# First chunk of a state-space layer: the order of its chain, a shared convolution, and slice 0 of the step sizes on its own

## The diff under test

In the first chunk, GpSimd now adds the taps of channel slices 0 and 2 (with products made on ScalarE), and VectorE makes those of slices 1 and 3 with fused multiply-adds. GpSimd's reciprocal roots for the later tokens move behind its adds; VectorE's sums of squares of these tokens come behind its part of the convolution. Slice 0 of the step sizes is made, stored and read back on its own, and its product with u goes to another tile, so that it doesn't wait for the store; slices 1 to 3 follow, with a store of their own issued after the first eight read-backs. In the later chunks the step sizes' last operation is four operations of one slice each, in turns 42 to 45, instead of one in turn 42; their single store waits for all four.

```diff
...
@@ -160,6 +160,9 @@
         late_loads = [(x_tok[:, c * CT:(c + 1) * CT, :], x_dram[c]) for c in range(1, CHUNKS)]
         late_loads += [(out_wT[:], by_slice(io["out_wT"])), (w1T[:], by_slice(io["w1T"])), (w3T[:], by_slice(io["w3T"]))]
 
+        def du_of(S):
+            return v[:, S % EK, :] if S else cv[:, 0, :]
+
         def rows_of(a):
             return a.rearrange("(s p) t -> p s t", p=P)
 
@@ -182,9 +185,9 @@
                     for dst, src in loads:
                         sp.dma_start(dst, src).then_inc(s, 16)
 
-                def store_steps(k):
-                    sp.wait_ge(s_dt, k + 1)
-                    sp.dma_start(rows_of(steps_d)[:, :, k * CHUNK:(k + 1) * CHUNK], v[:]).then_inc(s_dtd, 16)
+                def store_steps(k, first=0, end=EK):
+                    sp.wait_ge(s_dt, k * EK + end)
+                    sp.dma_start(rows_of(steps_d)[:, first:end, k * CHUNK:(k + 1) * CHUNK], v[:, first:end, :]).then_inc(s_dtd, 16)
 
                 def load_rows(src, dst, K):
                     k, s, i, j = K // GROUPS_A, K % GROUPS_A // PER_SLICE, K % PER_SLICE // 4, K % 4
@@ -193,15 +196,20 @@
                     return sp.dma_start(dst, channels)
 
                 def load_steps(K):
-                    if K % GROUPS_A == 0:
-                        sp.wait_ge(s_dtd, 16 * (K // GROUPS_A + 1))
+                    if K == PER_SLICE:
+                        sp.wait_ge(s_dtd, 32)
+                    elif K % GROUPS_A == 0 and K:
+                        sp.wait_ge(s_dtd, 16 * (K // GROUPS_A + 2))
                     if K >= DECAYS:
                         sp.wait_ge(s_scan, K - DECAYS + 1)
                     load_rows(steps_d, decay[:, K % DECAYS, :], K).then_inc(s_dtr[K % DECAYS], 16)
 
-                store_steps(0)
+                store_steps(0, 0, 1)
+                sp.wait_ge(s_dtd, 16)
                 for K in range(ALL):
                     k, at = K // GROUPS_A, K % GROUPS_A
+                    if K == DECAYS:
+                        store_steps(0, 1, EK)
                     if k + 1 < CHUNKS and at == 50:
                         store_steps(k + 1)
                     load_steps(K)
@@ -226,16 +234,17 @@
 
                 def step_times_u(S):
                     c, s = S // EK, S % EK
-                    pool.wait_ge(s_dt, c + 1)
-                    pool.wait_ge(s_xc, (c + 1) * EK)
-                    pool.wait_ge(s_dtd, 16 * (c + 1))
-                    pool.tensor_tensor(v[:, s, :], v[:, s, :], xc[:, c % 2, s, :], ALU.mult).then_inc(s_du, 1)
+                    pool.wait_ge(s_dt, S + 1)
+                    pool.wait_ge(s_xc, S + 1)
+                    if S:
+                        pool.wait_ge(s_dtd, 16 * (c + 2))
+                    pool.tensor_tensor(du_of(S), v[:, s, :], xc[:, c % 2, s, :], ALU.mult).then_inc(s_du, 1)
 
                 def rest_of_du(S):
                     pool.wait_ge(s_uhi, S + 1)
                     if S >= 2:
                         pool.wait_ge(s_uf, PER_SLICE // 2 * (S - 1))
-                    pool.tensor_tensor(du_lo[:, S % 2, :], v[:, S % EK, :], du_hi[:, S % 2, :].bitcast(F32), ALU.subtract).then_inc(s_ulo, 1)
+                    pool.tensor_tensor(du_lo[:, S % 2, :], du_of(S), du_hi[:, S % 2, :].bitcast(F32), ALU.subtract).then_inc(s_ulo, 1)
 
                 def add_tap(k, e, tap):
                     M = (k * EK + e) * (TAPS - 1) + tap
@@ -244,6 +253,14 @@
                     if tap:
                         pool.wait_ge(s_conv, M)
                     pool.tensor_tensor(cv[:, e, :], cv[:, e, :], taps[:, M % 2, :], ALU.add).then_inc(s_conv, 1)
+
+                def first_taps(n):
+                    e = 2 * (n // 3)
+                    pool.wait_ge(s_cv0, e + 1)
+                    pool.wait_ge(s_tap, 2 * n + 2)
+                    if n:
+                        pool.wait_ge(s_conv, 2 * n)
+                    pool.tensor_tensor(cv[:, e, :], cv[:, e, :], taps[:, n % 2, :], ALU.add).then_inc(s_conv, 2)
 
                 def root(k, layer):
                     n = k * 2 + layer
@@ -264,14 +281,13 @@
                 pool.memset(gather[:], 0.0).then_inc(s_const, 1)
                 pool.wait_ge(s_half, 1)
                 mean_roots(0)
+                for n in range(2 * (TAPS - 1)):
+                    first_taps(n)
                 mean_roots(1)
-                for e in range(EK):
-                    for tap in range(TAPS - 1):
-                        add_tap(0, e, tap)
-                for s in range(EK):
+                step_times_u(0)
+                rest_of_du(0)
+                for s in range(1, EK):
                     step_times_u(s)
-                    if s == 0:
-                        rest_of_du(0)
 
                 def turn(c):
                     pre = c + 1 < CHUNKS
@@ -327,7 +343,8 @@
                     if e == 0:
                         act.wait_ge(s_tail, k + 1)
                         if k:
-                            act.wait_ge(s_dt, k)
+                            act.wait_ge(s_dt, k * EK)
+                            act.wait_ge(s_ulo, 1)
                     act.activation(x_hist[:, e, TAPS - 1:], banks[:, bank, :], ACT.Copy)
                     act.activation(cv[:, e, :], banks[:, bank, :], ACT.Identity, scale=conv[:, e, TAPS - 1:TAPS], bias=vecs[:, 0, e:e + 1]).then_inc(s_cv0, 1)
 
@@ -340,12 +357,24 @@
                         act.wait_ge(s_conv, M - 1)
                     act.activation(taps[:, M % 2, :], x_hist[:, e, tap:tap + CHUNK], ACT.Copy, scale=conv[:, e, tap:tap + 1]).then_inc(s_tap, 1)
 
+                def first_products(n):
+                    e, tap = 2 * (n // 3), n % 3
+                    act.wait_ge(s_cv0, e + 1)
+                    if n >= 2:
+                        act.wait_ge(s_conv, 2 * n - 2)
+                    act.activation(taps[:, n % 2, :], x_hist[:, e, tap:tap + CHUNK], ACT.Copy, scale=conv[:, e, tap:tap + 1]).then_inc(s_tap, 2)
+
                 def keep_history(k):
                     act.wait_ge(s_tap, (k + 1) * EK * (TAPS - 1))
+                    if k == 0:
+                        act.wait_ge(s_first, 2 * (TAPS - 1))
                     act.activation(x_hist[:, :, 0:TAPS - 1], x_hist[:, :, CHUNK:CHUNK + TAPS - 1], ACT.Copy).then_inc(s_tail, 1)
 
                 def inner(k, e):
-                    act.wait_ge(s_conv, (k * EK + e + 1) * (TAPS - 1))
+                    if k or e % 2 == 0:
+                        act.wait_ge(s_conv, (k * EK + e + 1) * (TAPS - 1) if k else 3 * e + 6)
+                    else:
+                        act.wait_ge(s_first, (e // 2 + 1) * (TAPS - 1))
                     if k >= 2 and e == 0:
                         act.wait_ge(s_skip, (k - 1) * EK)
                         act.wait_ge(s_du, (k - 1) * EK)
@@ -372,7 +401,7 @@
                 def steps(k):
                     act.wait_ge(s_repp, k * 2 + 2)
                     if k:
-                        act.wait_ge(s_dtd, 16 * k)
+                        act.wait_ge(s_dtd, 16 * (k + 1))
                         act.wait_ge(s_uhi, k * EK)
                         act.wait_ge(s_ulo, k * EK)
                     for e in range(EK):
@@ -385,17 +414,34 @@
                         act.wait_ge(s_xc, (k + 1) * EK)
                         act.activation(cv[:], v[:], ACT.Abs).then_inc(s_soft, 1)
                     if n == 1:
-                        act.wait_ge(s_soft, k * 3 + 1)
+                        act.wait_ge(s_soft, k * 3 + 5)
                         act.activation(cv[:], cv[:], ACT.Exp, scale=-1.0).then_inc(s_soft, 1)
                     if n == 2:
-                        act.wait_ge(s_soft, k * 3 + 2)
+                        act.wait_ge(s_soft, k * 3 + 6)
                         act.activation(cv[:], cv[:], ACT.Ln, bias=1.0).then_inc(s_soft, 1)
+
+                def first_steps(first, end):
+                    n = 3 if first else 0
+                    act.wait_ge(s_repp, 2)
+                    for e in range(first, end):
+                        i = act.activation(v[:, e, :], banks[:, PRE, :], ACT.Identity, scale=vecs[:, 1, e:e + 1], bias=vecs[:, 2, e:e + 1])
+                    i.then_inc(s_v if first else s_soft, 1)
+                    if first:
+                        act.wait_ge(s_v, 1)
+                    else:
+                        act.wait_ge(s_soft, 1)
+                    act.wait_ge(s_xc, EK)
+                    act.activation(cv[:, first:end, :], v[:, first:end, :], ACT.Abs).then_inc(s_soft, 1)
+                    act.wait_ge(s_soft, n + 2)
+                    act.activation(cv[:, first:end, :], cv[:, first:end, :], ACT.Exp, scale=-1.0).then_inc(s_soft, 1)
+                    act.wait_ge(s_soft, n + 3)
+                    act.activation(cv[:, first:end, :], cv[:, first:end, :], ACT.Ln, bias=1.0).then_inc(s_soft, 1)
 
                 def round_du(S):
                     act.wait_ge(s_du, S + 1)
                     if S >= 2:
                         act.wait_ge(s_uf, PER_SLICE // 2 * (S - 1))
```

(40 more changed lines are left out.)

## The computation

```python
xn = x * rsqrt(mean(x * x, -1) + EPS) * norm_w
x_inner, z = split(einsum('bld,ed->ble', xn, in_proj_w), 2, -1)
xc = silu(causal_depthwise_conv(x_inner, conv_w, taps=4) + conv_b)      # 512 channels
x_ssm = einsum('bld,ed->ble', xc, x_proj_w)                             # 16 B, 16 C, 1 dt
dt = softplus(x_ssm[..., -1:] * dt_w[:, 0] + dt_b)
def step(h, inp):                                                       # 2048 steps, state 512 x 16
    h = exp(dt_t[..., None] * A) * h + (dt_t * u_t)[..., None] * B_t[:, None, :]
    return h, sum(h * C_t[:, None, :], -1) + D_param * u_t
y = scan(step, 0, (dt, B, C, xc)) * silu(z)
x = layernorm(x + y @ out_proj_w.T + x)
# then gated MLP with Hadamard, attention, experts
```

## The kernel as it stood

| | |
|---|---|
| Median of three runs | 1706.15 us (1701.97 to 1707.42) |
| The profiled execution | 1702.97 us, span 1701.2 us |
| Busy in the span: TensorE, VectorE, ScalarE, GpSimd | 80%, 61%, 48%, 35% |
| First scan of the first chunk starts | 82.83 us |
| Scans (256) | 324.6 us busy, mean 1268 ns |
| Mean granted clock of TensorE | 0.888 |

### One profiled run, no edit

How to read it: one execution, slowest core, us unless ns; L and a number is a source line. 1 busy time by engine, 2 the same in 40 slices (tenths; PEclk the granted TensorE clock), 3 DMA queues, 4 the chain that set the end, 5 groups by cost and what they waited for, 6 DMA issues and landing times. The chain is left out here.

```text
span 1701.2 us, 21720 instructions
## 1 busy us (share of the span) xinstructions
PE 1365.9 (80%) x7405; PEld 779.6 (46%) x7405; DVE 1036.8 (61%) x1509; ACT 808.3 (48%) x1117; POOL 587.8 (35%) x462
## 2 busy tenths in 40 slices
PE   4267687888877888873899998989719999999997
PEld 2022132243224324462434344333218888888886
DVE  2378996988798897138362733622555545555446
ACT  3567557756673552210485764867512222222221
POOL 3277786668676555020000000000022323333233
PEclk8676578998897899886999998999859999999998
DMA  4143432433243331000000000000033122321121
GB/s 166 51 141 107 158 130 82 141 119 106 91 151 110 109 129 61 0 20 0 2 1 2 2 2 3 1 2 2 5 100 114 63 87 91 90 84 62 59 63 56
DMA packets 67341, 117.56 MB, mean 69 GB/s; under 512 B 7584, under 2 KB 17056, under 8 KB 67232
## 3 DMA queue, kind: packets, MB, share of 16 engines
q1 hardware_dynamic: 67232, 116.19, 20.6%
HBM read 109.61 MB, written 6.55 MB: 68 GB/s over the span
## 5 line engine op out<-in xcount | busy, mean ns | idle before, releaser
L1048 ACT ACTIVATE probs<-banks 128x1024 f32<-128x1024 f32 (+3 forms) x320 | 269.0, 894 | 151.3 <-PE banks L1362 99.2
L225 POOL TENSOR_TENSOR h<-h,c_rep 128x1024 f32<-128x1024 f32 x128 | 302.3, 2362 | 65.1 <-DVE h L541 57.4
L541 DVE TENSOR_TENSOR_SCAN h<-decay,h_last,banks 128x512 f32<-128x512 f32 x256 | 324.6, 1268 | 0.0
L305 ACT ACTIVATE decay<-decay,a_rep 128x512 f32<-128x512 f32 x256 | 177.5, 717 | 122.0 <-DMA decay<-step_sizes 121.3
L531 DVE TENSOR_TENSOR banks<-banks,b_rep 128x512 f32<-128x512 f32 x256 | 173.6, 679 | 93.3 <-PE banks L701 93.3
L1570 POOL TENSOR_TENSOR h_lo<-e_hid,h_hi 128x512 fp32r<-128x512 f32 x96 | 124.1, 1292 | 283.7 <-ACT h_hi L1594 283.7
L1586 ACT ACTIVATE silu<-banks 128x512 f32<-128x512 f32 x96 | 57.4, 598 | 311.7 <-PE banks L1703 311.7
L1359 PE MATMUL banks<-qT,kT 128*128 128x512 bf16 (+3 forms) x640 | 167.9, 361 | 33.6 <-issue 20.1
L1622 DVE TENSOR_TENSOR gu<-silu,banks 128x512 f32<-128x512 f32 x96 | 66.1, 688 | 188.5 <-PE banks L1703 187.5
L1015 POOL TENSOR_TENSOR a_rstd<-a_var,half 128x4 f32<-128x4 f32 x4 | 4.1, 1017 | 470.3 <-DVE a_var L1204 470.3
L701 PE MATMUL banks<-du_hi,pick 32*128 32x512 f32 x256 | 73.9, 579 | 109.7 <-DVE h L541 87.9
(11 more groups left out here) (229 smaller groups left out, 2368.1 us busy)
## 6 DMA issues: line engine op xcount, KB each, us to landing
decay<-step_sizes SPq DMA_DIRECT2D x256, 256.0 KB
c_ring<-routing_weights SPq DMA_DIRECT2D x64, 192.0 KB, 2.8
c_ring<-routing_weights SPq DMA_DIRECT2D x64, 128.0 KB, 2.9
gu_raw<-in_gu_wT_dram SPq DMA_DIRECT2D x8, 768.0 KB, 4.5
step_sizes<-v SPq DMA_DIRECT2D x4, 1024.0 KB, 4.9
c_ring<-routing_weights SPq DMA_DIRECT2D x64, 64.0 KB, 2.4
down_raw<-in_down_wT_dram SPq DMA_DIRECT2D x8, 384.0 KB, 5.2
x_tok<-in_x_dram SPq DMA_DIRECT2D x4, 512.0 KB, 7.8
```

The source lines that it names most:

```text
L225: pool.tensor_tensor(h[:, Q % HELD, j:j + 2, :], h[:, Q % HELD, j:j + 2, :], c_rep[:, c % 2:c % 2 + 1, :].broadcast_to([P, 2, CHUNK]), ALU ...
L305: act.activation(decay[:, K % DECAYS, :], decay[:, K % DECAYS, :], ACT.Exp, scale=a_rep[:, column(K)]).then_inc(s_exp, 1)
L541: dve.tensor_tensor_scan(h[:, Q % HELD, j, :], decay[:, K % DECAYS, :], banks[:, U + K % 4, :], h_last[:, column(K)], ALU.mult, ALU.add).t ...
L1048: act.activation(probs[:, u % RING, 2 * hp:2 * hp + 2, off:], banks[:, 2 * (w % 2):2 * (w % 2) + 2, off:], ACT.Exp).then_inc(s_exp, 1)
```

## Forecast, written ahead of the run

The chain before the first scan was taken to bound the kernel, since no group runs until then and everything follows the loop: 1706.15 - 18.9 (chain) + 1.3 (later stores) = 1688.5 us, range 1682.5 to 1694.5.

## Timing with the edit

Slower: a run takes 0.75% more time than it did.

The changed kernel took 1717.64 us (median of four runs, 1712.85 to 1719.43) against 1704.47 us before (four runs): a ratio of 1.0075, interval 1.0062 to 1.0089. It is slower by 13 us where 17.6 us less was forecast. The profiled execution took 1712.85 us, with a span of 1711.0 us; it is the fastest of the four, so the traces show 9.8 us of the 13.

A forecast was written before the change was run, and what follows sets the result against it.

The forecast's parts named there:

- the chain: First chunk, before the first scan: that scan starts near 64 us instead of 82.83, 18.9 us earlier.
- the price of the spread: Later chunks' step sizes: store about 5.4 us later, costing 0 to 1 us in each of three chunks, 1.3 taken.
- The decay's slack: Inside the loop: the decay was ready some 5.5 us before its scan, so the later store costs little.
- The low rows: First chunk, after the weight transform: they come near 41 us instead of 54.77, 14 us earlier.
- VectorE's part of the convolution with the sums of squares behind it: First chunk: two blocks of three fused operations and the sums of squares (4.4 us) keep VectorE to about 31.
- the slice's own store and read-back: First chunk, slice 0: they hide behind slices 1 to 3, which hold ScalarE to about 59.5 us.
- the stages behind the loop: After the loop: everything follows the loop, so what the first chain loses the end loses too.
- The prediction's other case: Loop: three later stores each stop the scans for 7.10 us; 21 us come back, time 1709 us; no chance given.

## Afterwards

### Why the prediction was wrong

The main cause: the step sizes of the later chunks were spread over four turns of the loop, and that costs more than the shorter first chain gains. With the first chunk's part alone the kernel took 1693.1 us, 12.1 less than before; with the spread alone, on the kernel before, 1733.3 us, 28.7 more; with both 1717.6; and with the four slices put back into one turn of the changed kernel, 1700.8. The prediction had the chain at 18.9 us and the spread at 1.3.

**The step that failed most was the price of the spread.** The prediction had the store moving about 5.4 us later and the decay ready some 5.5 us ahead of its scan, so that this would cost 0 to 1 us in each of three chunks. This was read in the first chunk and carried to the others. In the first chunk it held: ScalarE waited 13.33 us for a decay, and the chunk took 138.8 us against 139.1. The second and third chunk lost 9.6 and 9.8 us. Four things explain that:

- VectorE itself lost time, a cost that the prediction left out. The four slices took 5.71 us where one operation had taken 3.14, and VectorE makes the scans: the four scan steps around the slices took 2.7 us longer in the second chunk and again in the third, before the late store could matter. In the first chunk these steps took 0.9 us longer, though the chunk as a whole did not.
- The delay was larger. In the second chunk the store came 12.4 us behind the first step-size operation instead of 3.2, so 9.2 later. Other work of VectorE's lies between the turns (drives, scans, two MLP products), and three of the four slices ran longer than the 0.67 us of the fastest: 1.54, 0.77 and 2.73 us.
- ScalarE has more behind the decay. Its order is fixed, and an MLP gate of the chunk before stands behind the decays that wait for the late reads. By the trace, TensorE waited 5.49 us for that gate, VectorE 4.95 us for TensorE's product, and 7.5 us went by between two scans. The decay's slack was a right number for the scan that reads it, and no number for the gate behind it. These two scans and the next lost 6.3 us of the second chunk's 9.6. No run took the gate away, but the chunk that lacks it lost nothing here, and where the gate came sooner, in the run told next, the stall was gone.
- The reads were in the same queue behind the store, and that alone is the larger part: with the store placed behind three more reads, as late as it was, the kernel took 1708.6 us, 9 less. The gate then came 5.1 us sooner behind the store, and the two scans lay 2.37 us apart instead of 7.5. In the second chunk 3.1 us of the 9.6 were left, 2.7 of them VectorE's own; in the third 5.7 of the 9.8. What the later products with u cost beside it was not separated.

**The chain: right in its direction, 6 us too long a gain.** The first scan was forecast near 64 us and came at 69.96. The low rows (what rounding leaves of the projected B, C and step-size rows, made on VectorE) were expected near 41 and came at 44.67. The term was the time of VectorE's part of the convolution with the sums of squares behind it: they were to end near 31 us, and VectorE was free for its next work, the weight transform, at 35.28. GpSimd's adds ran beside the six fused operations, which took 1.57 us each by the median, and beside the first two sums of squares, 1.48 and 1.50 us instead of 0.42. With GpSimd's adds cut to 8 columns they took 0.75 and 0.42 us each, and the first scan came at 66.98. Which operations hold each other up is what the Trainium skill tells, in "SBUF — State Buffer", section "Who interferes with whom": a VectorE instruction with two inputs in SBUF contends with a GpSimd instruction that reads SBUF, and the one that comes second blocks until the other is done. The traces agree: a step-size slice that began at 321.46 us, beside a GpSimd product of 321.28 to 323.63, took 2.73 us instead of 0.67 and ended at 324.19, 0.56 behind it, while the scan, with one input in PSUM, took 1.26 to 1.28 us throughout.

Another 1.5 us of the chain went to TensorE. From the low rows' first matmul to the step sizes took 5.07 us instead of 3.61. These windows (busy times of TensorE's matmuls, its weight loads, VectorE, ScalarE and GpSimd, then TensorE's granted clock, DMA share, GB/s) are of the changed kernel:

```profile
33.00:56.00 23.00, 9.83 (x14) 2.73 (x14) 12.38 (x24) 7.23 (x10) 2.29 (x1) 0.57 0.00 0
```

And of the kernel before:

```profile
48.80:60.00 11.20, 7.44 (x14) 1.95 (x14) 4.52 (x5) 2.67 (x5) 0.00 (x0) 0.80 0.00 0
```

The 14 matmuls from the projection to the step sizes lay in a stretch with a mean granted clock of 0.57 of full instead of 0.80 (the two levels are 1.2 and 2.4 GHz); the last six of them came after TensorE had waited 6.18 us for the low rows in the changed kernel and 1.40 before.

What was right: the slice's own store and read-back hid behind slices 1 to 3, and the stages behind the loop kept their 1029 us, so each microsecond of the loop was one at the end. The prediction's other case, in which each of the three later stores stops the scans for 7.10 us, named the right place and came to 21 us; the loop lost 22.7. That the numbers are so near is luck: one of the three stores cost next to nothing, the other two chunks lost 9.6 and 9.8 us, 2.7 of each on VectorE itself, and 3.5 us were lost in a chunk without such a store.

Open: the fourth chunk took 142.7 us against 139.2, though no step sizes are made in it. A profile with the four slices in one turn had 142.9 there too. Both lose it in the same two places, 1.7 us behind the 27th scan and 1.6 behind the 43rd, and both have a granted clock of 0.86 over this chunk, against 0.88 before. So this part is not put down to the spread, and whether the clock is its cause is not shown.

### What to carry to other kernels

Before an operation is cut up and strewn over later turns of a software pipeline, ask what the pieces cost on the engine that sets the pace (here 5.71 us against 3.14), and ask what is released only by its last piece, and what stands behind that in a queue with a fixed order, of the DMA issuer as of the engines: slack counts for everything behind the wait, not for its first reader alone. Price a slot in a steady chunk, not in the first one, which lacks the work of the chunk before it. Work divided between two engines isn't done in half the time if they hold each other up, as VectorE and GpSimd did here (1.57 us an operation against 0.75); take the operation's duration from a stretch in which the other engine runs.

### What the runs showed of the hardware that was not expected

One operation of one shape, VectorE's fused multiply-add of 128x512 floats from SBUF, took 0.75 us with GpSimd nearly idle and 1.57 us (median) with GpSimd adding. With the step sizes as four slices in one turn nine of ten runs lay near 1690 or near 1701 us. A profile of either kind has the same first scan within 0.4 us and the same rest; the loop takes 13 us more in the longer one, with a granted clock of 0.87 instead of 0.90 over the third chunk. Which of the two causes the other is open.
